# Bias parts on twelve rows, SiLU first, four remainder buffers, and rows of ones in pieces

## What was changed

- The six bias vectors are loaded as 12 rows of 128 values ahead of the first weights. GpSimd makes the three parts on that tile, and three transfers lay them out as the three rows of `bias`. The product takes three rows of a tile of ones as its weights. The clearing of `rb`, the selecting matrix and the second load of biases are gone.
- ScalarE computes the SiLU of both condition vectors before the square root of the first layer norm.
- `rest` has four buffers in place of two, in both attentions.
- The rows of -1 in `kr` are filled in four pieces, among GpSimd's work of the last four units of the first MLP. The tiles that overlay each other are put in another order for it.
- TensorE has nine more idle products after the second group of transposes and eight in place of four ahead of the first attention.

```diff
@@ -219,7 +219,7 @@
         x = sb("x", [P, NT, D])
         xn = sb("xn", [P, NT, D])
         y = xn[:, :, :].rearrange("p a b -> p (a b)").rearrange("p (c t) -> p c t", c=KC)
-        rest = xn[:, 0:4, :].rearrange("p a b -> p (a b)").rearrange("p (c t) -> p c t", c=2)
+        rest = xn[:, :, :].rearrange("p a b -> p (a b)").rearrange("p (c t) -> p c t", c=4)
         att = xn
         hT = sb("hT", [P, KC, T])
         h_hi = sb("h_hi", [P, KC, T], F32R)
...
@@ -240,15 +240,16 @@
         raw = sb("raw", [P, 4, KC, D])
 
 
-        ((packed, wf_hi, wf_lo, wd, nib, sgn, dbl, r16, gl, it, it_hi, it_lo), (_, v1, g, qT, cum, km), (nat,),
+        ((wf_hi, wf_lo, gl, it, it_hi, it_lo, packed, wd, nib, sgn, dbl, r16), (v1, g, qT, km, _, _, cum), (_, nat),
          (qr, kr)) = overlay(
-            [("packed", [P, 3 * F0], I32), ("wf_hi", [P, 2, 6 * P], F32R), ("wf_lo", [P, 2, 6 * P], F32R),
-             ("wd", [P, 2, 6 * P], F32), ("nib", [P, 6 * P], U16), ("sgn", [P, 6 * P], U16),
-             ("dbl", [P, 6 * P], BF16), ("r16", [P, 4 * P], U16), ("gl", [P, 2, HALF], F32),
-             ("it", [P, 2, HALF], F32), ("it_hi", [P, 2, HALF], F32R), ("it_lo", [P, 2, HALF], F32R)],
-            [("packed_", [P, 3 * F0], I32), ("v1", [P, NT, 2, VW], F32), ("g", [P, NT, D], F32),
-             ("qT", [P, KC, T], F32), ("cum", [P, 4, 2, VW], F32), ("km", [P, 2, 2, VW], F32)],
-            [("nat", [P, 3 * F0], F32)],
+            [("wf_hi", [P, 2, 6 * P], F32R), ("wf_lo", [P, 2, 6 * P], F32R), ("gl", [P, 2, HALF], F32),
+             ("it", [P, 2, HALF], F32), ("it_hi", [P, 2, HALF], F32R), ("it_lo", [P, 2, HALF], F32R),
+             ("packed", [P, 3 * F0], I32), ("wd", [P, 2, 6 * P], F32), ("nib", [P, 6 * P], U16),
+             ("sgn", [P, 6 * P], U16), ("dbl", [P, 6 * P], BF16), ("r16", [P, 4 * P], U16)],
+            [("v1", [P, NT, 2, VW], F32), ("g", [P, NT, D], F32), ("qT", [P, KC, T], F32),
+             ("km", [P, 2, 2, VW], F32), ("gap", [P, 7168 - 2 * NT * VW - NT * D - KC * T - 4 * VW], F32),
+             ("packed_", [P, 3 * F0], I32), ("cum", [P, 4, 2, VW], F32)],
+            [("gap2", [P, 7168], F32), ("nat", [P, 3 * F0], F32)],
             [("qr", [P, NH, H, HALF], BF16), ("kr", [P, NH, H, HALF], BF16)])
         nat3 = nat[:, :].rearrange("p (m x) -> p m x", m=3)
         (qk,), (pt,), (parts3,) = overlay([("qk", [P, NT, 2 * D], F32)], [("pt", [P, 4, 2, HALF], F32)],
...
@@ -269,8 +270,9 @@
         t2 = sb("t2", [P, 2, HALF])
         osb = t1
         rb = sb("rb", [P, T])
-        bias = sb("bias", [P, 6 * D], BF16)
-        sel = sb("sel", [P, P], BF16)
+        brow = sb("brow", [12, P])
+        bpart = sb("bpart", [12, 3, P], BF16)
+        bias = sb("bias", [3, 6 * D], BF16)
         rope_c = sb("rope_c", [P, 2, NT, DH])
         rope_s = sb("rope_s", [P, 2, NT, DH])
         vec = sb("vec", [P, 7, KC])
...
@@ -350,14 +352,16 @@
             for i, n in enumerate(["L0_attn_bo", "L1_attn_bv", "L1_attn_bo", "L1_ffn_ln1_w", "L1_ffn_ln2_w"]):
                 load(vrow[4 + 2 * i:6 + 2 * i, :], a[n].rearrange("(c p) -> c p", p=P), "ld_vec")
 
+            load(brow[:, :], a["bias_rows"].rearrange("(c p) -> c p", p=P), "ld_bias")
             wm0 = a["L0_wmod"].rearrange("(c p) n -> p c n", p=P)
             load(wmod0[:, :, 0:512], wm0[:, :, 0:512], "ld_wmod0")
             for i, n in enumerate("qkvgo"):
                 load(raw0[:, i], a[f"L0_attn_W{n}"].rearrange("(o p) k -> p o k", p=P), "ld_raw0")
-            sp.wait_ge(S["bias_z"], 1)
-            load(rb[0:P:32, 0:4 * D], a["bias_rows"][0:4 * D].partition_broadcast(4), "ld_bias")
             load(rope_c[:, :, :, :], a["rope_cos"].rearrange("p (l t d) -> p l t d", l=2, t=NT), "ld_rope")
             load(rope_s[:, :, :, :], a["rope_sin"].rearrange("p (l t d) -> p l t d", l=2, t=NT), "ld_rope")
+            sp.wait_ge(S["bias_s"], 4)
+            for i in range(3):
+                load(bias[i:i + 1, :], bpart[:, i, :], "bias_ok")
             load(wmod0[:, :, 512:1536], wm0[:, :, 512:1536], "ld_wmod0b")
             load(packed[:, 0:F0], a["L0_ffn_gate_W_packed"], "ld_packed")
             load(packed[:, F0:2 * F0], a["L0_ffn_up_W_packed"], "ld_packed")
...
@@ -366,8 +370,6 @@
             for i, n in enumerate("qkvo"):
                 load(raw[:, i], a[f"L1_attn_W{n}"].rearrange("(o p) k -> p o k", p=P), "ld_raw1")
             load(a_nat[:, :, :], a["L1_ffn_A"].rearrange("(o p) r -> p o r", p=P), "ld_a")
-            sp.wait_ge(S["bias_ok"], 1)
-            load(rb[0:P:32, 0:2 * D], a["bias_rows"][4 * D:6 * D].partition_broadcast(4), "ld_bias")
             sp.wait_ge(S["b_zero"], 1)
             for i in range(3):
                 load(b_raw[32 * i:32 * i + R, :], a["L1_ffn_B"], "ld_b")
...
@@ -474,8 +476,10 @@
                     m = mm3(dst, h_hi[:, kc, t * P:(t + 1) * P], h_lo[:, kc, t * P:(t + 1) * P],
                             w_hi[:, kc, c0:c1], w_lo[:, kc, c0:c1], kc == 0, kc == KC - 1 and b0 is None)
                 if b0 is not None:
-                    pe.wait_ge(S["bias_ok"], 1 + b0 // T)
-                    m = pe.matmul(dst, sel[:, :], bias[:, b0:b0 + c1 - c0], start=False, stop=True)
+                    if b0 == 0 and t == 0:
+                        pe.wait_ge(S["spin_ok"], 1)
+                        pe.wait_ge(S["bias_ok"], 48)
+                    m = pe.matmul(dst, spin[0:3, 0:P], bias[:, b0:b0 + c1 - c0], start=False, stop=True)
                 return m
 
             def attention_transposes(k):
...
@@ -701,6 +705,7 @@
             pe.wait_ge(S["ln_f"], 12)
             idle(8, 0)
             spread_transposes(1)
+            idle(9, 4)
 
 
             def attention(l):
...
@@ -721,7 +726,7 @@
                         pe.wait_ge(S["att_w"], 8 * (l + 1) + i + 1)
 
                 if l == 0:
-                    idle(4, 3)
+                    idle(8, 3)
                 loaded = []
                 for what, i, *at in ORDER:
                     if what == "max":
...
@@ -753,7 +758,7 @@
                         if kt == 0 and at[0] == 0:
                             if blk == 0:
                                 idle(6, 4)
-                                pe.wait_ge(S["kr_ones"], 1)
+                                pe.wait_ge(S["kr_ones"], 4)
                             nb = len(BLOCKS) * l + blk
                             pe.wait_ge(S[f"m_ld{nb % 2}"], 16 * (nb // 2 + 1))
                         if i >= 1:
...
@@ -919,7 +924,7 @@
                 def middle(w):
                     act.wait_ge(S["sp_r"], 8 * l + w + 1)
                     half, n = divmod(w, 4)
-                    act.copy(piece(l, n, half)[:, (1, 2)[n % 2], :], rest[:, w % 2, :]
+                    act.copy(piece(l, n, half)[:, (1, 2)[n % 2], :], rest[:, w % 4, :]
                              ).then_inc(S["sp_m"], 1)
 
                 for w in range(first, last + 1):
...
@@ -1005,8 +1010,8 @@
             act.wait_ge(S["vec_t"], 1)
             act.copy(vec[:, :, :], bank[4][:, 0:7 * KC].rearrange("p (i c) -> p i c", c=KC)).then_inc(S["vec_ok"], 1)
             act.wait_ge(S["vec_ok"], 1)
+            act.activation(silc[:, :, :], vec[:, 0:2, :], ACT.Silu).then_inc(S["silu_c"], 1)
             layer_norm_std(0)
-            act.activation(silc[:, :, :], vec[:, 0:2, :], ACT.Silu).then_inc(S["silu_c"], 1)
             for i in range(4):
                 weight_hi(i, w_hi, i * D)
             layer_norm_mod(0)
...
@@ -1213,15 +1218,15 @@
                     if w < last:
                         half, n = divmod(w, 4)
                         dve.wait_ge(S["sp_h"], 8 * l + w + 1)
-                        if w >= 2:
-                            dve.wait_ge(*low_part(l, w - 2))
-                        dve.tensor_tensor(rest[:, w % 2, :], bank[w % 4][:, :],
+                        if w >= 4:
+                            dve.wait_ge(*low_part(l, w - 4))
+                        dve.tensor_tensor(rest[:, w % 4, :], bank[w % 4][:, :],
                                           piece(l, n, half)[:, (0, 1)[n % 2], :], ALU.subtract
                                           ).then_inc(S["sp_r"], 1)
                     if first < w <= 2:
                         half, n = divmod(w - 1, 4)
                         dve.wait_ge(S["sp_m"], 8 * l + w)
-                        dve.tensor_tensor(piece(l, n, half)[:, (2, 0)[n % 2], :], rest[:, (w - 1) % 2, :],
+                        dve.tensor_tensor(piece(l, n, half)[:, (2, 0)[n % 2], :], rest[:, (w - 1) % 4, :],
                                           piece(l, n, half)[:, (1, 2)[n % 2], :], ALU.subtract).then_inc(S["sp_l"], 1)
 
             def scaled_product(u, w, f_sem, ok_sem, ok_base):
...
@@ -1510,7 +1515,6 @@
 
         @block.gpsimd
         def _(pool):
-            pool.memset(rb[:, :], 0.0).then_inc(S["bias_z"], 1)
             pool.memset(ident[:, :], 0.0).then_inc(S["idz"], 1)
             pool.memset(bd[:, :], 1.0).then_inc(S["idz"], 1)
             pool.memset(minus1[:, :], -1.0)
...
```

(50 more changed lines are left out.)

## What the kernel has to compute

```python
mod = (silu(c0) @ L0_wmod).reshape(1, 6, 1, -1)           # sa, ca, ga, sb, cb, gb
h = layernorm(x) * (1 + ca) + sa
q, k, v, g = h @ Wq.T + bq, h @ Wk.T + bk, h @ Wv.T + bv, sigmoid(h @ Wg.T + bg)
x = x + ga * (linear_attention(elu(rope(q)) + 1, elu(rope(k)) + 1, v, g) @ Wo.T + bo)   # 16 heads of 16
h = layernorm(x) * (1 + cb) + sb
x = x + gb * mlp0(h)                                       # 4-bit weights, 2048 wide
mod = (silu(c1) @ L1_wmod).reshape(1, 6, 1, -1)
h = layernorm(x) * (1 + ca) + sa
q, k, v = rope(h @ Wq.T + bq), rope(h @ Wk.T + bk), h @ Wv.T + bv
x = x + ga * (causal_softmax_attention(q, k, v) @ Wo.T + bo)
h = layernorm(x) * (1 + cb) + sb
x = x + gb * block(h)                                      # causal attention, and an MLP of 1024 with low-rank terms
```

## Where the time went without the edit

| what | value |
|---|---|
| median of 3 executions | 713.77 us (713.38 to 720.05) |
| the profiled execution: its time, its span | 716.44 us, 714.7 us |
| busy: TensorE, VectorE, ScalarE, GpSimd | 651.3, 463.9, 334.4, 164.6 us |
| chain that ended last, by engine | TensorE 47%, issue 22%, GpSimd 12%, VectorE 11%, ScalarE 3% |
| granted TensorE clock, mean | 0.976 of full speed |

### Its profile

One profiled execution on the slowest core, in us unless ns is written; L12 is line 12 of the kernel. 1 busy time (PEld: TensorE's weight loads), 2 busy tenths in 40 slices (PEclk: granted clock), 3 DMA queues, 4 the chain that ended last, 5 costly groups with the idle time before them and its releaser, 6 DMA issues.

```text
span 714.7 us, 10679 instructions
## 1 busy us (share of the span) xinstructions
PE 651.3 (91%) x3977; PEld 409.9 (57%) x3977; DVE 463.9 (65%) x970; ACT 334.4 (47%) x531; POOL 164.6 (23%) x200
## 2 busy tenths in 40 slices
PE   3699988999999979799999998888999999989996
PEld 3576746777777747444444434574554444368885
DVE  5868776777777388688988801656689887243223
ACT  3335143333333333336567685561555657843332
POOL 6601133555555431210000000030000001002231
PEclk9999599999999999899999999997999999999999
DMA  9502320000000001573000000037420000050001
GB/s 319 164 1 89 89 82 0 23 22 23 1 0 1 0 1 44 182 218 91 3 2 1 2 2 1 0 98 223 134 81 2 2 2 3 1 176 1 0 1 59
DMA packets 36335, 38.35 MB, mean 54 GB/s; under 512 B 3958, under 2 KB 35204, under 8 KB 36028
## 3 DMA queue, kind: packets, MB, share of 16 engines
q1 hardware_dynamic: 36284, 37.68, 16.7%
HBM read 30.13 MB, written 7.34 MB: 52 GB/s over the span
## 4 chain that ended last, share of the span: by engine, by line
PE 47%; issue 22%; POOL 12%; DVE 11%; ACT 3%; DMA 2%; SPq 2%; POOLq 0%; DVEq 0%; ACTq 0%
POOL it_lo L1601 9%; PE psum L777 9%; PE psum L737 8%; PE psum L763 8%; PE psum L452 3%; PE psum L454 3%; PE psum L453 3%; POOL wd L1580 2%; PE psum L495 2%; PE psum L566 2%; SPq L408 2%; PE psum L766 2%; PE psum L740 2%; DVE m L1280 2%; DVE stats L1103 1%
## 5 line engine op out<-in xcount | busy, mean ns | idle before, releaser
L957 ACT ACTIVATE pt<-psum 128x1024 f32<-128x1024 f32 (+1 forms) x192 | 148.0, 811 | 92.9 <-PE psum L766 64.7
L1280 DVE TENSOR_REDUCE mx<-psum 128x1 f32<-128x512 f32 (+3 forms) x216 | 132.4, 665 | 16.3 <-PE psum L737 8.3
L737 PE MATMUL psum<-kr,qr 96*128 96x512 bf16 (+3 forms) x384 | 111.0, 341 | 5.4 <-DMA kr<-parts_scratch 2.5
L1601 POOL TENSOR_TENSOR it_lo<-it,it_hi 128x512 fp32r<-128x512 f32 x48 | 67.3, 1401 | 153.6 <-ACT it_hi L1001 153.6
L763 PE MATMUL psum<-qr,kr 99*128 99x512 bf16 (+3 forms) x384 | 97.6, 327 | 1.5 <-ACT pt L957 1.3
L777 PE MATMUL psum<-pt,vp 128*32 128x512 f32 (+3 forms) x768 | 81.7, 498 | 0.0
L452 PE MATMUL psum<-h_hi,wf_hi 128*128 128x512 f32 x192 | 75.5, 393 | 1.7 <-issue 1.7
L737 PEld LDWEIGHTS psum<-kr,qr 96*128 96x128 bf16 x384 | 37.1, 100 | 67.5 <-DVE mx L1280 29.4
L453 PE MATMUL psum<-h_lo,wf_hi 128*128 128x512 f32 x192 | 75.0, 390 | 0.0
L454 PE MATMUL psum<-h_hi,wf_lo 128*128 128x512 f32 x192 | 74.9, 390 | 0.0
L1001 ACT CAST it_hi<-it 128x512 fp32r<-128x512 f32 x48 | 29.8, 622 | 95.7 <-DVE it L1355 95.7
(11 more groups left out here) (204 smaller groups left out, 1111.2 us busy)
## 6 DMA issues: line engine op xcount, KB each, us to landing
qr<-parts_scratch SPq DMA_DIRECT2D x48, 128.0 KB, 2.7
kr<-parts_scratch SPq DMA_DIRECT2D x48, 128.0 KB, 2.6
parts_scratch<-parts SPq DMA_DIRECT2D x12, 384.0 KB, 3.5
wmod<-in_L_wmod SPq DMA_DIRECT2D x1, 1536.0 KB, 6.1
parts_scratch<-qr SPq DMA_DIRECT2D x4, 384.0 KB, 3.3
x<-in_L_attn_x SPq DMA_DIRECT2D x2, 512.0 KB, 4.0
wmod<-in_L_wmod SPq DMA_DIRECT2D x1, 1024.0 KB, 7.2
packed<-in_L_ffn_gate_W_packed SPq DMA_DIRECT2D x1, 1024.0 KB, 9.2
```

The lines of the kernel that those rows point to most:

```text
L737: m = pe.matmul(b, qr[0:PARTS_ROWS, c, h, (qt - 4 * c) * P:(qt - 4 * c + 1) * P], kr[0:PARTS_ROWS, ch, h, 0:w], start=True, stop=not diag)
L957: act.activation(pt[:, n % 4, :, 0:w], psum[:, b:b + 2, 0:w], ACT.Exp, scale=0.25).then_inc(S["ex"], 1)
L1280: dve.tensor_reduce(dst, bank[at[0]][:, 0:k * w].rearrange("p (k w) -> p k w", k=k), AX, ALU.max).then_inc(S["p1_mx"], 1)
L1601: pool.tensor_tensor(it_lo[:, N % 2, :], it[:, N % 2, :], it_hi[:, N % 2, :].bitcast(F32), ALU.subtract).then_inc(S["it_l"], 1)
```

## Measured

Run time went down by 0.65%.

The kernel after takes 711.31 us (median of 20 executions, 706.70 to 715.72), the kernel before in the same executions 715.0 us (712.02 to 721.2). The ratio is 0.9935, 95% interval 0.9909 to 0.9961: 4.6 us faster (2.8 to 6.5: 715.0 us times one minus the ratio and its bounds). The forecast was 7.8 us and 706.0 us. It started from 713.8 us, the median of three executions of the kernel before; the 20 executions measured beside the kernel after have 715.0, and these 1.2 us are no error of a step.

The account below looks back on a forecast made before the run. The prediction took the start to be bound by a ScalarE, TensorE and VectorE chain ending in the first projection. Its terms, 6.7 + 0.6 + 0.5 = 7.8 us, took 713.8 to 706.0 us, range 702.8 to 709.5.

Parts of the forecast that it names:

- earlier start of the first projection: At the kernel's start: SiLU first and GpSimd's shorter bias work bring the first projection forward, 6.7 us.
- fill taken out of VectorE's way: At the layer norm: the 6.92 us fill of k's rows leaves, a small VectorE operation takes 0.17 not 0.80; 0.6 us.
- buffers and idle products: Around attention: four remainder buffers remove VectorE waits, extra idle products fill a 3.9 us TensorE wait; 0.5 us for both.
- SiLU first: At the start: SiLU needs only the vectors, copied at 7.53, so its products end near 13; 1.8 us go.
- GpSimd's short bias work: Before the first projection: a 12-row tile replaces whole-tile work from 12.9 to 23.6 us, beside which VectorE was slow.
- earlier modulation: At the start: modulation copied out about 14.2 instead of 16.06 us, with SiLU first; 1.8 us.
- onep: VectorE instruction before the first projection, 1.80 us beside GpSimd's whole-tile bias work; 1.4 us counted as gain.
- the weights' low halves: VectorE work before the first projection, 2.12 us against 1.28; 0.8 us counted as gain.
- the high halves: VectorE work before the first projection, 1.59 us against 0.75; 0.8 us counted as gain.
- the low halves: Two VectorE low halves before the first projection, 3.20 us against 1.28 later; 1.9 us counted as gain.
- What follows is a chain that shifts whole.: After the first projection's start: the 6.7 us gained there carries through the following chain unchanged.
- a danger: At the first projection: bias transfers queued behind the weights land late, holding TensorE and later loads some 8 us: 714 us.

## Afterwards

### Why the forecast was too high

The direction was right and the size was not: 7.8 us were forecast and 4.6 measured, and the median of 711.31 us lies above the range of 702.8 to 709.5. The forecast added up an earlier start of the first projection (6.7 us), a fill taken out of VectorE's way (0.6) and buffers and idle products (0.5). What it left out is the main cause of the shortfall: the change puts the bias product on three rows instead of 128. By its row this product takes as long as before, but the products around it no longer overlap with it, and this costs 0.28 us each time (a period of 1.90 us and not 1.62): 4.5 us in the first projection, and 1.1 us in the second, where four such periods lie ahead of the first parts sent out.

- The start. The forecast held that SiLU first and GpSimd's short bias work bring the first projection forward by 6.7 us. It starts at 17.77 us and not at 24.98: 7.2 us. Term by term the rows give 2.3 us for the earlier modulation (1.8 forecast), 1.6 for the small operation behind it, onep (1.4), 0.8 for the weights' low halves (0.8), 0.5 for the high halves (0.8) and 1.9 for the low halves (1.9). With SiLU put back behind the square root, the first product started at 20.62 us, so that step is worth 2.85 us and not the 1.8 forecast; by the time of the whole kernel (712.68 us) it can't be told apart. With GpSimd doing its old whole-tile work on a tile that nobody reads, the first product started at 23.32 us and the kernel took 717.86 us, with a ratio to the kernel before of 1.0030 (1.0001 to 1.0060). So such work of GpSimd does slow VectorE, by 5.55 us as it was placed in that run, 1.9 us earlier than in the kernel before. The two values add up to 8.4, more than 7.2, so they aren't independent shares of it. The Trainium skill says in SBUF — State Buffer, section "Who interferes with whom", that a VectorE instruction with two inputs in SBUF contends with a GpSimd instruction that reads SBUF, and so do VectorE's copies, casts and operations with a scalar in their two-port modes. The traces agree in most places: low halves, which read two tiles, took 3.20 us beside GpSimd and 1.29 without it; high halves, which are casts, took 2.70 us beside it and 0.42 each without; and onep, started at 16.26, ended at 18.06 us, where an instruction of GpSimd's ended at 18.03. Not in all: with GpSimd's old work put beside the new kernel, the weights' low halves took 1.29 us at 17.95, although GpSimd converted a tile until 19.04.

- "What follows is a chain that shifts whole." This step failed: it carries the lead at the first product unchanged through both projections. The change rewrites the bias product inside that chain, and the forecast took its cost as unchanged and gave it no term. The lead of 7.2 us at the first product was 4.0 us when the projection ended (55.73 against 51.76 us). Sixteen bias products at 0.28 us are 4.5 us; against that the first six products stood 0.23 us apart after and 0.43 before, which gave back 1.2 us. These 1.2 us aren't shown to belong to the change: of the seven kernels profiled, two have 0.23 us there (the kernel after, and the one with the product on 64 rows) and five have 0.43, among them the kernel after with SiLU put back and with the product on 128 rows, which starts at 17.62 us. (The granted clock reads full speed there in the traces, so they don't show why.)

  In the second projection a tile takes 2.61 us where it took 2.33, and the lead shrinks by 1.1 us (from 7.6 us at the first rope step to 6.5 where the first parts go out).

  With the bias product on 128 rows, zeros below the three, and nothing else changed but GpSimd's clearing of that tile, the period was 1.62 us again, the projection ended at 48.62 us and the kernel took 707.91 us, ratio 0.9865 (0.9819 to 0.9911) against 0.9935 (0.9909 to 0.9961). With three rows in the kernel before, which leaves out two parts of each bias, the period there rose to 1.90 us and the kernel took 720.62 us against 715.07, ratio 1.0053 (1.0022 to 1.0084). On 64 rows the product cost the same as on three (period 1.91 us, ratio 0.9928). Products on 96 rows stand among products on 128 rows in the causal attention 0.06 us from start to start, without a gap. So it is shown that the number of rows makes the cost; why it does is not shown by the traces alone.

- The Trainium skill has a rule that bears on this in TensorEngine Tiling, section "Tiling Modes": "Changing tiling mode (not just tile) drains the TensorE", and lists modes for 32, 64 and 128 rows. If a product takes the smallest mode that holds its rows, which is an inference here, 3 and 64 rows cost by that rule and 96 don't, and the traces agree in all three. What they show is that the weights of the next product are no longer loaded beside the bias product: TensorE's loader is idle for 0.23 us behind it.

- The fill of k's rows was forecast at 0.6 us. The small operation beside it went from 0.80 to 0.17 us, and the lead from 7.06 us at the first update of x to 7.69 at the next projection: 0.63. No run had this part alone. SBUF — State Buffer of the Trainium skill says in the same section that VectorE's two-port modes contend with GpSimd, and that the one that issues first blocks the other for its whole instruction. The trace agrees, if the small operation ran in such a mode: the fill of 6.92 us ended at 258.25 us, and the small operation, started at 257.49, at 258.29.

- The remainder buffers and the idle products were forecast at 0.5 us. GpSimd's four low parts run on without a gap (4.50 us), and the transfers behind them are still issued six in 3.82 us. Between the first parts sent out and the second group of transfers to `qr` the lead grew from 6.49 to 6.84 us (274.07 against 280.56, 291.29 against 298.13). The extra idle products also kept TensorE's clock at full speed for the first products of q and k, where it was at half before (after 3.88 us of idle time, now 1.02); the lead at the first of them is 7.5 us (289.41 against 296.92). All five kernels profiled with these idle products have a length of 0.22 or 0.23 us for that product, and the two without have 0.31. The forecast took them for mere filling. No run had these parts alone.

- The forecast named a danger, that the three transfers which lay out the bias land late and hold TensorE up. It didn't come: the bias product ran at 19.31 us, behind its own products, and nothing waited for them.

The sum in place of the forecast's: 7.2 at the start, less 4.5 and 1.1 for the bias products, plus 0.6 for the fill and 0.4 for the rest are 2.6 us; with the 1.2 for the faster first products they are 3.8. The measured 4.6 us (2.8 to 6.5) lies above both; the first sum is just outside the interval and the second within it. The step that failed accounts for 5.6 us; that the shortfall is only 3.2 is partly luck, as the start gained 0.5 us more than forecast and the rest isn't explained by these rows.

### What to carry to other kernels

When a product is made smaller by giving it fewer rows, ask which rows its neighbours use. A product on 3 or 64 rows between products on 128 cost 0.28 us here, although its own row in the profile showed the same 0.38 us; with zeros up to 128 rows the cost was gone (a period of 1.62 us), and the earlier start was kept (17.62 us). Look at the time from start to start and at the loader's idle time, not at the length of the product; and before a lead is carried down a chain, check every instruction in the chain that the diff rewrites.

### What else the runs showed of the hardware

TensorE's granted clock fell from full speed to half (2.4 to 1.2 GHz) in each profiled execution during the linear attention, at another time and for another length each. TensorE was busy throughout the 2 us ahead of the fall in the two kernels shown; with SiLU put back behind the square root it fell near 80 us, and TensorE was busy for 0.94 of the 2 us from 78. Windows of 2 us of the kernel before, then of the kernel after (start and end, length, busy time of TensorE, its loader, VectorE, ScalarE and GpSimd with the number of instructions, granted clock, DMA share, GB/s).

```profile
70.00:72.00 2.00, 2.00 (x23) 1.52 (x22) 1.62 (x5) 0.37 (x1) 0.73 (x1) 1.00 0.00 0
72.00:74.00 2.00, 2.00 (x15) 1.66 (x14) 1.71 (x6) 0.37 (x1) 0.21 (x1) 0.57 0.03 8
...
88.00:90.00 2.00, 2.00 (x4) 0.76 (x3) 0.95 (x2) 0.38 (x1) 0.19 (x1) 0.67 0.54 140
```

```profile
68.00:70.00 2.00, 2.00 (x23) 1.46 (x22) 2.00 (x7) 0.37 (x1) 0.24 (x1) 1.00 0.04 8
70.00:72.00 2.00, 2.00 (x14) 1.66 (x14) 1.97 (x7) 0.18 (x1) 0.48 (x1) 0.68 0.00 0
...
80.00:82.00 2.00, 2.00 (x11) 1.67 (x10) 1.86 (x10) 1.62 (x3) 0.00 (x0) 0.76 0.48 154
```

The clock was low for about 17 us before and 10 us after, and with the bias product on 128 rows from 65 to 82 us again. The lead of the kernel after grew from 4.0 us at the end of the first projection to 7.1 us at the end of the linear attention and its output (88.9 against 96.0 us), where the change does nothing. By an estimate from these rows, 7 us less at half the clock are 3.5 us of TensorE's work, about this much. The lead also grows from 6.84 us in the first causal attention to 8.6 at the end, which no run here explains. So the pair of profiles overstates the change, and the medians over many executions are what counts here; what decides how long the clock stays low is not shown by these runs.
